# Relational graph attention: a wait for all landed gathers of k every sixteenth gather, and 30 lookups by one-hots in layer 2

**Trace summary.** How to read it: one execution, slowest core, us unless ns; L and a number is a source line. 1 busy time by engine, 2 the same in 40 slices (tenths; PEclk the granted TensorE clock), 3 DMA queues, 4 the chain that set the end, 5 groups by cost and what they waited for, 6 DMA issues and landing times.

```text
span 2637.9 us, 45081 instructions
## 1 busy us (share of the span) xinstructions
PE 2551.4 (97%) x10749; PEld 1771.7 (67%) x10749; DVE 1040.6 (39%) x2057; ACT 1141.7 (43%) x3156; POOL 1726.4 (65%) x1797
## 2 busy tenths in 40 slices
PE   7999999999979999999988999999998999999998
PEld 6765555555559999999986555555554455555554
DVE  8520401222158888888886010000002233222332
ACT  2321111111129999999976111111111566666564
POOL 1257777777527777777744777777770677777675
PEclk9999999999989999999989999999999999999999
DMA  6662243323329999999853333222222999999997
GB/s 203 184 167 60 61 120 84 84 72 84 84 79 318 312 319 313 319 311 322 307 198 102 110 95 89 68 68 59 70 66 60 319 322 324 324 318 328 314 339 253
DMA packets 163285, 503.02 MB, mean 191 GB/s; under 512 B 59455, under 2 KB 59862, under 8 KB 162702
## 3 DMA queue, kind: packets, MB, share of 16 engines
q0 software_dynamic: 99696, 353.91, 40.4%
q1 hardware_dynamic: 55104, 144.46, 17.2%
q10 hardware_dynamic: 8396, 3.49, 0.6%
HBM read 414.42 MB, written 87.24 MB: 190 GB/s over the span
## 4 chain that ended last, share of the span: by engine, by line
PE 92%; DVE 3%; DMA 2%; issue 1%; ACT 1%; ACTq 0%; POOL 0%; DVEq 0%; SPq 0%; POOLq 0%
PE banks L638 43%; PE banks L747 22%; PE banks L770 10%; PE banks L766 10%; PE banks L543 2%; PE banks L509 2%; DMA ring<-xr_table,row_idx 1%; DVE ring L1184 1%; PE banks L659 1%; PE banks L559 1%; PE banks L530 1%; DMA qkw<-in_L_gnn_k 0%; DVE big L1423 0%; DVE big L1421 0%; DMA x_turned<-work 0%
## 5 line engine op out<-in xcount | busy, mean ns | idle before, releaser
L638 PE MATMUL banks<-work 128*125 128x384 f32 x3600 | 1175.5, 487 | 1.2 <-DVEq L1320 1.2
L1142 POOL DMA_INDIRECT ring<-xr_table,row_idx x880 | 834.1, 948 | 369.0 <-PE banks L770 143.7
L638 PEld LDWEIGHTS banks<-work 128*125 128x125 f32 x3600 | 673.2, 188 | 473.8 <-issue 4.2
L1120 POOL DMA_INDIRECT big<-k_table,row_idx x830 | 797.9, 961 | 254.5 <-issue 248.3
L898 ACT COPY ring<-banks 125x384 f32<-125x384 f32 x300 | 143.6, 479 | 1050.3 <-PE banks L638 1050.3
L747 PE MATMUL banks<-ring,work 128*125 128x193 f32 x3520 | 580.7, 327 | 6.3 <-ACT work L926 6.3
L747 PEld LDWEIGHTS banks<-ring,work 128*125 128x125 f32 x3520 | 580.4, 188 | 6.7 <-issue 6.7
L926 ACT ACTIVATE work<-work,wE 128x125 f32<-128x125 f32 x1760 | 548.9, 388 | 36.8 <-DVE work L1466 23.1
L1481 DVE TENSOR_TENSOR big<-big,banks 125x772 f32 x440 | 421.7, 958 | 70.8 <-PE banks L747 52.4
L766 PE MATMUL banks<-ring,work 128*125 128x384 f32 x880 | 358.8, 490 | 14.5 <-DMA ring<-xr_table,row_idx 14.5
L770 PE MATMUL banks<-ring,work 128*125 128x386 f32 x880 | 360.1, 491 | 0.0
(11 more groups left out here) (221 smaller groups left out, 917.5 us busy)
## 6 DMA issues: line engine op xcount, KB each, us to landing
xr_table<-ring SPq DMA_DIRECT2D x75, 337.8 KB
xr_table<-ring SPq DMA_DIRECT2D x75, 336.9 KB
x_turned<-work SPq DMA_DIRECT2D x40, 375.0 KB, 4.0
work<-x_turned SPq DMA_DIRECT2D x40, 375.0 KB, 4.0
ring<-xr_table,row_idx POOLq DMA_INDIRECT x880, 4.9
work<-in_L_gnn_W SPq DMA_DIRECT2D x36, 384.0 KB, 6.4
big<-k_table,row_idx POOLq DMA_INDIRECT x830, 2.4
work<-in_x SPq DMA_DIRECT2D x26, 336.0 KB
```

Of the source, the lines that this page charges most:

```text
L638: last = pe.matmul(bank[u % DBANKS][0:TN, 0:n_cols], xT_slot(k, TN)[:, c, :], w_cols(r, first, n_cols)[:, c, :], start=(c == 0), stop=(c = ...
L1120: nc.gpsimd.indirect_dma_start(k_at(l, st), None, ktab[l], bass.IndirectOffsetOnAxis(ap=row_idx[:, st:st + 1], axis=0)).then_inc(s["k_gath ...
L1142: nc.gpsimd.indirect_dma_start(ring[:, st % GS, 0:ROWW[l]], None, xrtab[l], bass.IndirectOffsetOnAxis(ap=row_idx[:, st:st + 1], axis=0)).t ...
```

**Old kernel.**

| | before |
|---|---|
| time, median of 3 runs | 2643.95 us (2640.5 to 2648.41) |
| profiled execution | 2639.63 us, span 2637.9 us |
| granted clock of TensorE, mean | 0.989 |
| TensorE busy (PE) | 2551.4 us, 97% |
| VectorE (DVE), ScalarE (ACT), GpSimd (POOL) busy | 1040.6, 1141.7, 1726.4 us |
| gathers of k (L1120), both layers | 830, 797.9 us busy on GpSimd |
| dense products (L638), both layers | 3600 matmuls, 1175.5 us |
| stretch of 36 dense matmul records of layer 2 beside one lookup, and distance to the start of the next | 11.64 us, 11.83 us |

**Reference program.**

```python
def rgat_conv(x, W, q, k, b, src, dst, etype, heads, out_ch, n_nodes):
    xr = jnp.einsum('nd,rdf->rnf', x, W)
    oi = xr[etype, dst]
    oj = xr[etype, src]
    alpha = jax.nn.leaky_relu(oi @ q + oj @ k, 0.2)
    m = jax.ops.segment_max(alpha, dst, num_segments=n_nodes)
    e = jnp.exp(alpha - m[dst])
    z = jax.ops.segment_sum(e, dst, num_segments=n_nodes)
    a = e / (z[dst] + 1e-16)
    msg = (a[:, :, None] * oj.reshape(-1, heads, out_ch)).reshape(-1, heads * out_ch)
    return jax.ops.segment_sum(msg, dst, num_segments=n_nodes) + b

h = jax.nn.elu(rgat_conv(x, W1, q1, k1, b1, ...))
x = _layernorm(x + rgat_conv(h, W2, q2, k2, b2, ...))
```

**Patch.** In layer 2, three steps per one-hot group are looked up in place of two, so 30 in place of 20, and 410 in place of 420 are gathered. In both layers GpSimd waits before every sixteenth gather (16, 32, ... 400: 25 times in a layer) until all gathers issued so far have landed. The pacing by PE stays.

```diff
     LOOKED = range(3, 8)
-    PER = [3, 2]
+    PER = [3, 3]
     FOUND = [2 * len(LOOKED) * n for n in PER]
     BEFORE = [0, FOUND[0]]
     GROUPS = 2 * len(LOOKED)
     KCOLS = NT * R
     PACE = 4
+    REST = 16
 
     def units_before(n):
 
...
                     m = n // KG
                     if n % KG == 0 and m >= 2:
                         pool.wait_ge(s["k_gathered"][m % 2], 16 * KG * (m // 2))
+                    if n % REST == 0 and n > 0:
+                        for g in range(2):
+                            begun = sum(1 for j in range(n) if j // KG % 2 == g)
+                            pool.wait_ge(s["k_gathered"][g], 16 * begun)
                     if n % PACE == 0 and units_before(n) > 0:
                         pool.wait_ge(s["dense_done"], 2 * UNITS + units_before(n))
                     nc.gpsimd.indirect_dma_start(
```

**Forecast.** TensorE was taken to bound the kernel, with GpSimd gathering beside it. Lookups of 2 us and waits of 1 and 8.4 us gave some 11 us; leaning towards dearer rests made it +15 us: 2659 us, range 2645 to 2676.

**Effect.** Run time went up by 1.6%.

The changed kernel took 2685.0 us (median of 9 executions, 2674.48 to 2712.83) against 2644.37 us before (median of 10, 2638.66 to 2648.80): ratio 1.0158, 95% interval 1.0126 to 1.0190. It is slower by about 41 us. The rows of after come from an execution of 2684.02 us, 44.4 us above the profiled one of before. One line was added ahead of the functions and four more at the rest, so L638, L694, L766 and L1120 of before are L639, L695, L767 and L1125 of after.

The account below looks back on a forecast made before the run.

Parts of the forecast that it names:

- what bounds, and the path: Dense products of both layers: TensorE bounds, GpSimd is bound by itself; gathers matter only if the last lands after the fourth turn.
- the lookups: Layer 2, TensorE: ten more lookups at about 0.2 us each, 2 us.
- the price of a rest: GpSimd, both layers: each wait for all landings before a sixteenth gather costs 1.65 us, 41 us a layer.
- the release: GpSimd, at each rest: going on after the awaited landing takes 0.5 us.
- the 41 us of the sum: GpSimd, each layer: time added by 25 rests at 1.65 us each.
- 1 and 8.4 us: TensorE at the fourth turn of k: forecast waits for the last gather in layer 1 and layer 2.
- the landing: GpSimd, at each rest: the newest gather lands 2.4 us after its start, less the usual 1.25 us between gathers.
- what a wait costs TensorE: Fourth turn of k, both layers: only standing still was counted, about 1 us in layer 1 and 8.4 us in layer 2.
- a rest of 2 us: Case with landings beside big stores above the median: both layers wait, 9 and 17 us, and the sum is 29 us.

**Why the prediction was wrong.**

**The main cause.** Before every sixteenth gather of k GpSimd waits until all gathers have landed; 25 such rests delay it by 54 us in layer 1 and 51 us in layer 2, against a slack of 40 us in layer 1 and of 30 us in layer 2 (18 us, and 12.5 us from the ten gathers that are dropped; slack is the time from the last landing to the fourth turn of k). TensorE turns the gathered k in four columns between its dense products, and the fourth turn needs every gather. The last gather now lands after TensorE has come to that turn; TensorE stands still for 11.0 and 17.9 us, and then runs at the lower clock, which costs 2.6 and 2.4 us more. With the rests taken out the kernel took 2644.92 us, as before (ratio 1.0009); with half of them 2648.57 us, and no wait in its profile; with a pure delay of 2.16 us at the same places, which waits for no DMA, 2686.91 us, as with the rests.

**Right: what bounds, and the path.** The prediction said that TensorE bounds the dense stages, that GpSimd is bound by itself at 1.25 us a gather and not by its pacing, and that the rests count only where the last gather lands after the fourth turn. The two new waits are at that turn and nowhere else, and the loss has the threshold that follows: 12 rests a layer cost next to nothing (2648.57 us), 25 do not. The direction, slower, was right too.

**Right: the lookups.** They were put at 2 us; alone they made the kernel 2.2 us slower, which its interval (0.9998 to 1.0020) can't tell from nothing.

**Wrong: the price of a rest.** This is the step that failed. The prediction took 1.65 us: 2.4 us from a gather's start to its landing, less 1.25 us, and 0.5 us for the release. Measured are 2.16 and 2.04 us. Times 25 that is 13 and 10 us more GpSimd time per layer than the 41 us of the sum, and behind the slack nearly all of it goes to TensorE: waits of 11.0 and 17.9 us stand where 1 and 8.4 us were forecast. The terms, one by one:
- the release was sized well, by luck. It is 0.26 us where the wait that holds comes first and 0.75 to 0.85 us where a wait already met stands ahead of it; over the 25 rests the mean is 0.52 us. With the order of the waits turned, eleven of the thirteen dear ones fell to the cheap price, and the kernel took 2666.94 us in one execution, against 2640.61 us before;
- the landing is the term that was mis-sized. 2.4 us is the median; the sum over 25 rests needs the mean, and that was 2.89 us in layer 1 and 2.77 us in layer 2. The trace of before had it: 2.94 and 2.72 us, which give 2.19 and 1.97 us a rest. The maxima beside the median, 6.2 us in layer 2 and 12.4 us in layer 1, hinted at it. While nobody waited for single gathers, late landings were hidden; a rest pays for each one that it meets;
- the late landings come in bursts. An undisturbed rest costs 1.2 to 1.45 us with the cheap release (a gather 2.5 to 2.7 us after the one before it), but ten of the 50 rests took 4.2 to 6.0 us from start to start. At four rests in a row of layer 2 (224 to 272) the load of the next dense tile, 375 KB, was issued 3.1 to 4.3 us before GpSimd went on, in one of them 1.28 us after the last gather; 16 gathers and such a rest take about as long, 23.2 to 23.8 us, as it is from one tile load to the next, 23.9 us, so the rests kept meeting it. Of the other six, three of layer 1 had such a load within 1.5 us of the newest gather too; what made the last three late is open.

The Trainium skill, "DMA: Bandwidth & Descriptors", section "Queues, rings and completion order", says that a DMA's semaphore increment is written only after every earlier write of that DMA engine, across its queues. The rests that met the tile load agree with it (4.10 us of idle time against 1.5 to 2.2 us). In the run with the order of the waits turned the rests fell elsewhere against the loads, and those of 240 to 272 in layer 2, no longer met by one at the same moment, took 2.5 to 2.7 us in place of 4.5 to 5.0 us. So the late landings moved with the load, which SyncE issues 0.3 us behind the last of six stores; whether the load or those stores made them late, and whether by this ordering, no run here tells.

**Wrong: what a wait costs TensorE.** The sum counted only the time of standing still. In the 18 us of the wait of layer 2 the granted clock fell, and the 4 us behind it ran at 0.50, 1.2 in place of 2.4 GHz; the first unit took 6.44 us in place of 4.03 us. Both layers together lost 5 us so. The Trainium skill, "TensorE: Matmul & The Clock Gate", section "What's actually happening", names the same two levels, the lower one for an engine that was idle; the trace agrees.

**The range.** Its upper end, 2676 us, lies 32 us above the time before. For a rest of 2 us, with landings above the median, the prediction had worked out 29 us, waits of 9 and 17 us, and then only leaned towards it, to 15 us. The measured prices are 2.04 and 2.16 us, and with waits of 17.9 and 11.0 us, 5 us for the clock and 2 us for the lookups that case gives 36 us of the 41 us. What is left, 5 us of the medians, is not assigned; in the two profiled executions, 44.5 us apart, 6.3 us of the difference arose outside of the dense stages, where the change does nothing, and 1.5 us at one more unit that ran at a granted clock of 0.53.

**What to carry to other kernels.**

An engine beside the critical path has a slack that can be read: when its last result lands, and when the bounding engine asks for it. A delay below the slack costs next to nothing and above it costs nearly in full, with a surcharge for the clock of TensorE after a standstill; so where the sum of delays comes near the slack, the price of one delay has to be known well, and half as many of them cost 0.3% here where all of them cost 1.6%. A wait for a landing is paid at the landing time of that moment, bursts included: many such waits are priced by the mean of the landings, here 2.7 to 2.9 us, and not by the median of 2.4 us. And such a wait should be first on the semaphore that holds.

**What the runs showed of the hardware that was not expected.**

On GpSimd, a wait whose value had been reached, standing ahead of a wait that held, added about 0.5 us: from the landing to the next gather 0.75 us passed in place of 0.26 us, and that was gone at 22 of 26 places once the order was turned; the other four have a third wait ahead, which stayed there. Where that time goes is open; no run took the idle wait away altogether.

A gather of k issued just ahead of a tile load let GpSimd go on 5.04 us after its start where 2.5 to 3.1 us is usual.
